# Stacked q and k tiles of a fused attention and feed-forward kernel: written by ScalarE and VectorE instead of copied by DMA

## The edit

ScalarE and VectorE write the high and low parts of q and k of every chunk straight into the stacked tiles. For this each split of 128 partitions becomes two of 64, in some of which the result goes to the other half of the partitions than its input. The upper copy of q is made on VectorE by two copies (`double_q`), after `x1T_low` of the same turn. The tiles `qk0` and `k12` and the ten DMA copies per chunk are gone. `x1T` waits for both halves of a split, the scores for the copies and halves.

```diff
@@ -191,27 +189,6 @@
                     sp.dma_start(xT_in[n % 2][:, k].rearrange("p (b t) -> p b t", b=CB),
                                  xt_v[n][:, k]).then_inc(xT_loaded[n % 2][k], 16)
-
-            def copy(dst, src, done):
-                sp.dma_start(dst.bitcast(F32), src.bitcast(F32)).then_inc(done, 16)
-
-            def stack_q(n):
-                copy(qdup[0:D], qk0[0:D], stacked_q0)
-                copy(qdup[D:P], qk0[0:D], stacked_q0)
-
-            def stack(n):
-                sp.wait_ge(qk_lo, n * 2 - 1)
-                stack_q(n)
-                copy(kst[0][0:D], qk0[D:P, 1], stacked_q0)
-                copy(kst[0][D:P], qk0[D:P, 0], stacked_q0)
-                sp.wait_ge(qk_lo, n * 2)
-                stack_k12(n)
-
-            def stack_k12(n):
-                copy(kst[1][0:D], k12[0:D, 0], stacked_12)
-                copy(kst[1][D:P], k12[0:D, 1], stacked_12)
-                copy(kst[2][0:D], k12[D:P, 1], stacked_12)
-                copy(kst[2][D:P], k12[D:P, 0], stacked_12)
...
@@ -236,13 +213,10 @@
             sp.dma_start(wd_raw[1], w_down[1]).then_inc(wd_in[1], 16)
             load_xT(2)
-            sp.wait_ge(s_done, HEADS)
-            stack(1)
 
             def turn(c):
                 n = c + 1
                 load_xT(n + 2)
-                stack(n + 1)
                 store_y(c - 1)
...
@@ -439,7 +411,13 @@
             def qk_high(n, k, banks=ps_a):
                 act.wait_ge(qk_done, n * 2 + k - 1)
-                high((qk0, k12)[k][:, 0], banks[k][:], qk_hi)
+                if k == 0:
+                    act.wait_ge(s_done, n * HEADS)
+                    high(kst[0][D:P], banks[0][D:P], qk_hi)
+                    high(qdup[0:D, 0], banks[0][0:D], qk_hi)
+                else:
+                    high(kst[1][0:D], banks[1][0:D], qk_hi)
+                    high(kst[2][D:P], banks[1][D:P], qk_hi)
...
@@ -684,9 +662,22 @@
 
             def qk_low(n, k, banks=ps_a):
-                dst = (qk0, k12)[k]
-                dve.wait_ge(qk_hi, n * 2 + k - 1)
-                low(dst[:, 1], banks[k][:], dst[:, 0], qk_lo)
+                done = n * 4 - 4 + 2 * k
+                dve.wait_ge(qk_hi, done + 1)
+                if k == 0:
+                    low(kst[0][0:D], banks[0][D:P], kst[0][D:P], qk_lo)
+                else:
+                    low(kst[1][D:P], banks[1][0:D], kst[1][0:D], qk_lo)
+                dve.wait_ge(qk_hi, done + 2)
+                if k == 0:
+                    low(qdup[0:D, 1], banks[0][0:D], qdup[0:D, 0], qk_lo)
+                else:
+                    low(kst[2][0:D], banks[1][D:P], kst[2][D:P], qk_lo)
+
+            def double_q(n):
+                dve.wait_ge(qk_lo, n * 4 - 2)
+                for part in range(2):
+                    dve.tensor_copy(qdup[D:P, part], qdup[0:D, part].bitcast(F32)).then_inc(q_doubled, 1)
...
@@ -864,6 +855,8 @@
                     qk_low(n + 1, 1)
                 x1T_low(n)
+                if turn_more:
+                    double_q(n + 1)
                 pair_up(c, 1, 2)
...
@@ -1035,6 +1029,7 @@
             x1T_low(0)
             gate_max(1)
+            double_q(1)
             first_turn()
...
@@ -1105,9 +1100,9 @@
                 elif u == 0:
                     pe.wait_ge(v_ready, n * PAIRS + 1)
-                    pe.wait_ge(stacked_q0, n * 64)
+                    pe.wait_ge(q_doubled, n * 2)
                 elif u == 1:
-                    pe.wait_ge(stacked_12, n * 64)
+                    pe.wait_ge(qk_lo, n * 4)
                 if n > 0 and u >= behind:
...
@@ -1152,7 +1147,7 @@
             def x1T(n, k, turn_more=True):
                 if turn_more:
-                    pe.wait_ge(qk_lo, n * 2 + (1 + k))
+                    pe.wait_ge(qk_lo, n * 4 + 2 * (1 + k))
                 pe.wait_ge(x1_ready, n * NT + NT)
                 turn_tiles(x1[n % 3], k, x1T_done)
```

More of the change, by code:

```diff
@@ L88, in seq_postln_kernel @@
         xT_l = sb("xT_l", [P, KT, TOK], F32R)
-        qk0 = sb("qk0", [P, 2, TOK], F32R)
-        k12 = sb("k12", [P, 2, TOK], F32R)
         qdup = sb("qdup", [P, 2, TOK], F32R)
@@ L156, in seq_postln_kernel @@
         qk_done, qk_hi, qk_lo = sem("qk_done"), sem("qk_hi"), sem("qk_lo")
-        stacked_q0, stacked_12 = sem("stacked_q0"), sem("stacked_12")
+        q_doubled = sem("q_doubled")
         v_done, v_ready = sem("v_done"), sem("v_ready")
@@ L253, in _ @@
             load_x(2)
-            stack(2)
             sp.wait_ge(x1_ready, 2 * NT)
@@ L258, in _ @@
                 turn(c)
-            stack(CHUNKS - 1)
             for c in range(CHUNKS - 4, CHUNKS - 1):
@@ L995, in first_turn @@
                 x1T_low(1)
+                double_q(2)
                 pair_up(0, 1, 2)
```

## The program it belongs to

```python
q = x @ Wq
gate = softmax(x @ Wg)
for i in range(3):
    k, v = x @ Wk[i], x @ Wv[i]
    scores = einsum('btd,bsd->bts', q, k) * (decay[i] ** expn * causal)
    blended += gate[..., i:i+1] * einsum('bts,bsd->btd', scores, v)
x = layernorm(x + blended @ Wo * out_scale)
h = silu(x @ w_gate) * (x @ w_up)
y = layernorm(x + keep_2_of_4(h) @ w_down)
```

## Baseline

| | |
|---|---|
| median time | 413.42 us |
| profiled execution's own time | 412.39 us |
| its span | 409.8 us |
| TensorE busy (PE) | 397.4 us, 97% |
| VectorE busy (DVE) | 322.7 us, 79% |
| ScalarE busy (ACT) | 195.1 us, 48% |
| GpSimd busy (POOL) | 150.3 us, 37% |
| granted TensorE clock, mean | 0.997 |
| chain that ended last | PE 86%, DVE 7% |
| waits of TensorE's matmuls, all listed | 7.5 us in 7 waits: on `blhl`, `x`, `still`, `x1T_l`, `hs_l`, `xT_h` and `k` |
| copies into `qdup` and `kst`, by DMA | 14 of 256 KB, 14 and 28 of 128 KB |

### Profiler output for the unedited kernel

How to read it: one execution, slowest core, us unless ns; L and a number is a source line. 1 busy time by engine, 2 the same in 40 slices (tenths; PEclk the granted TensorE clock), 3 DMA queues, 4 the chain that set the end, 5 groups by cost and what they waited for, 6 DMA issues and landing times.

```text
span 409.8 us, 6614 instructions
## 1 busy us (share of the span) xinstructions
PE 397.4 (97%) x2499; PEld 351.5 (86%) x2499; DVE 322.7 (79%) x555; ACT 195.1 (48%) x403; POOL 150.3 (37%) x202
## 2 busy tenths in 40 slices
PE   8978998999999999999999999999999999989995
PEld 4967887889898998889889898989988898878895
DVE  3864789967979588786979679696897968776996
ACT  5745447340854238351573507743284515635542
POOL 2527324042540516322461316504264143625015
PEclk9999999999999999999999999999999999999998
DMA  5973030800037000540008200270004200010003
GB/s 158 316 228 90 0 103 14 218 2 2 1 75 208 2 0 2 141 142 1 2 0 209 75 2 0 42 192 2 0 2 108 73 0 2 0 53 0 2 0 102
DMA packets 19233, 26.31 MB, mean 64 GB/s; under 512 B 1785, under 2 KB 14722, under 8 KB 19202
## 3 DMA queue, kind: packets, MB, share of 16 engines
q1 hardware_dynamic: 18914, 25.64, 22.5%
q10 hardware_dynamic: 288, 0.27, 0.2%
HBM read 12.52 MB, written 4.20 MB: 41 GB/s over the span
## 4 chain that ended last, share of the span: by engine, by line
PE 86%; DVE 7%; POOL 2%; issue 2%; ACT 1%; DMA 1%; POOLq 0%; ACTq 0%; DVEq 0%
PE ps_g L1051 7%; PE ps_g L1052 7%; PE ps_g L1053 7%; PE ps_u L1051 7%; PE ps_u L1053 7%; PE ps_u L1052 7%; PE ps_y L1200 6%; PE ps_y L1202 6%; PE ps_y L1201 6%; PE ps_a L1115 4%; PE ps_a L1052 2%; PE ps_a L1053 2%; PE ps_a L1051 2%; PE ps_a L1132 2%; PE ps_a L1133 2%; PE ps_a L1057 2%
## 5 line engine op out<-in xcount | busy, mean ns | idle before, releaser
L480 ACT ACTIVATE sil_all<-ps_g 128x512 f32<-128x512 f32 x64 | 37.8, 591 | 108.8 <-PE ps_g L1053 108.8
L781 DVE TENSOR_TENSOR h_all<-sil_all,ps_u 128x512 f32<-128x512 f32 x64 | 43.8, 684 | 31.4 <-PE ps_u L1053 26.7
L1200 PE MATMUL ps_y<-wd_h,hs_h 128*128 128x256 f32 x224 | 64.7, 289 | 0.9 <-DVE hs_l L679 0.9
L1202 PE MATMUL ps_y<-wd_h,hs_l 128*128 128x256 f32 x224 | 62.5, 279 | 0.0
L1201 PE MATMUL ps_y<-wd_l,hs_h 128*128 128x256 f32 x224 | 62.5, 279 | 0.0
L486 ACT ACTIVATE habs<-h_all 128x512 f32<-128x512 f32 x64 | 40.1, 626 | 33.3 <-DVE h_all L781 28.2
L1051 PE MATMUL ps_g<-x1T_h,wgu_h 128*128 128x512 f32 x128 | 51.8, 405 | 1.1 <-DVE x1T_l L679 1.1
L1051 PE MATMUL ps_u<-x1T_h,wgu_h 128*128 128x512 f32 x128 | 51.5, 403 | 0.0
L1052 PE MATMUL ps_g<-x1T_l,wgu_h 128*128 128x512 f32 x128 | 50.6, 395 | 0.0
L1053 PE MATMUL ps_g<-x1T_h,wgu_l 128*128 128x512 f32 x128 | 50.5, 395 | 0.0
L1053 PE MATMUL ps_u<-x1T_h,wgu_l 128*128 128x512 f32 x128 | 50.5, 395 | 0.0
(11 more groups left out here) (239 smaller groups left out, 1009.4 us busy)
## 6 DMA issues: line engine op xcount, KB each, us to landing
xT_in<-in_x_t SPq DMA_DIRECT2D x16, 256.0 KB, 4.7
xin<-in_x SPq DMA_DIRECT2D x8, 512.0 KB, 5.5
qdup<-qk SPq DMA_DIRECT2D x14, 256.0 KB, 3.5
kst<-k SPq DMA_DIRECT2D x28, 128.0 KB, 2.7
out_y<-x SPq DMA_DIRECT2D x7, 512.0 KB, 3.6
h_all<-in_w_gu SPq DMA_DIRECT2D x4, 512.0 KB, 7.9
kst<-qk SPq DMA_DIRECT2D x14, 128.0 KB, 3.8
x<-in_w_down SPq DMA_DIRECT2D x1, 512.0 KB, 9.6
```

What stands on the lines that cost most here:

```text
L480: act.activation(sil[m % 2], ps_g[m % 2][:], ACT.Silu).then_inc(sil_ready, 1)
L781: dve.tensor_tensor(h[g][:, m], sil[m % 2], ps_u[m % 2][:], ALU.mult).then_inc(h_ready, 1)
L1200: pe.matmul(dst, hs_h[g][:, m, cols], wd_h[:, g, j], start=opens, stop=False, skip_group_check=True)
L1202: mm = pe.matmul(dst, hs_l[g][:, m, cols], wd_h[:, g, j], start=False, stop=closes, skip_group_check=True)
```

## Measured

New time over old: 1.034, so slower.

The kernel became slower: 426.75 us (median of 4 runs, 425.1 to 428.9) against 413.21 us before (412.32 to 413.76), a ratio of 1.034 with a 95% interval of 1.031 to 1.037, or 13.5 us more. The forecast had the direction, but 9.0 us of it: 426.75 lies above the range of 418.0 to 425.5.

The account below looks back on a forecast made before the run. TensorE, busy 97% of the span, was taken to set the end; 1.2 us at the hand-over plus 0.4 at the mask, 1.6 in six turns, makes 9.6, taken as 9: 422.4 us, range 418.0 to 425.5.

Parts of the forecast that it names:

- No slack at the hand-over of the bank: Turn's end: k's low part finishes at 216.72 us, transposes overwriting its bank are due about 216.73, so any delay stalls TensorE.
- 64 partitions cost as much as 128: VectorE's split halves: an operation on 64 partitions takes 0.68 us against 0.69 us on 128.
- Halves spaced 0.6 us: Each whole subtraction becomes two halves about 0.6 us apart; x1's second transposes come, and TensorE stands still, about 1.2 us.
- The copies 0.7 us back to back, VectorE 1.8 us late: VectorE's two q copies take about 0.7 us together, leaving VectorE about 1.8 us behind and TensorE 1.2.
- Slack of 0.2 us at the first mask of the next turn, and none won back: VectorE, without pause until that mask, has only 0.2 us in hand; costs TensorE a further 0.4 us, not regained later.
- Six turns, and chunk 1 at no cost: Chunks 2 to 7 each pay 1.6 us, 9.6 us in all; chunk 1, prepared during start-up with VectorE pauses, costs nothing.
- hidden slack: Slack the profile rows hide, for which the predicted 9.6 us over six turns was taken as 9.
- That copies in VectorE's pauses might leave TensorE's course alone: Strongest counter-case: delayed copies and halves fall into VectorE's pauses, stacked tiles come sooner, giving 413.2 us; no change had chance 0.05.

## Afterwards

### Why the direction was right and the size was wrong

**The cause.** The change puts work on VectorE at the end of each turn, just ahead of the places where TensorE, busy for 97% of the span before, needs VectorE's results: the two subtractions that give the low parts of q and k become four of 64 partitions, and two copies of q follow. The ten DMA copies per chunk that go away were in none of TensorE's listed waits. With VectorE's halves alone in the old kernel the time was 423.77 us against 412.78 us beside it, with its two copies alone 417.95 us, and with the new kernel's copies given back to the DMA queue 422.72 us; all of it together took 426.75 us against 413.21 us.

**No slack at the hand-over of the bank: right.** The prediction took it that TensorE stands still as soon as the split of k ends later. The transposes of x1 overwrite the bank that holds k, and they had been due at the moment its split was finished. After the change they wait for the split in every turn, 9.2 us over six turns, and that wait stays when the copies leave VectorE (8.1 us).

**64 partitions cost as much as 128: right.** The halves take 0.68 to 0.69 us each, as the whole subtraction did.

**Halves spaced 0.6 us: wrong, and this is the step that failed.** The prediction took the spacing from full operations that follow each other on the same partitions, and the hand-over was to come 1.2 us later. Measured, it comes 1.55 us later. An operation that starts on other partitions than the one before it began only after that one had ended: the first half of q to the second 0.73 us, the first half of k to the second 0.72 us, where two whole subtractions in a row were 0.61 us apart. The first half of k was put off in the same way behind the operation ahead of it, on all partitions, 1.24 us from start to start (222.43 to 223.67) against 1.15 before (214.89 to 216.04), which the prediction did not count. These three make up the 0.35 us to within 0.01. With the subtraction simply done twice on all partitions the kernel took 419.71 us, with the halves 423.77 us. The row that the prediction used for the length of a half showed it already: that half started at 9.90 us, and the copy that followed it on other partitions at 10.62 us, 0.72 us later, not 0.6.

**The copies 0.7 us back to back, VectorE 1.8 us late: too low for the same reason.** (The prediction's own terms, 1.2 and 0.7, make 1.9 and not 1.8.) The copies themselves are 0.34 us apart, but the first waits for the end of the subtraction before it, and the minimum after them for the end of the second. Together they put VectorE off by about 0.9 us, and its whole lag is 2.42 us.

**Slack of 0.2 us at the first mask of the next turn, and none won back: right in the sum, but not in the place.** VectorE is 2.42 us late at that mask too, and the turn is 2.18 us longer, so 0.24 us were in hand. With the copies alone the turn grew by 0.67 us, which is 0.91 less 0.24. The extra wait after the hand-over was sized at 0.4 us and is 0.63 (2.18 - 1.55). The prediction had all of it at the mask. In the trace a load of the next turn's gate and up products waits for VectorE some 3.5 us ahead of that (235.56 against 239.10 us) and takes 0.35 us of it, and the mask takes the other 0.28; the mask, which comes last, still sets the sum.

**Six turns, and chunk 1 at no cost: right but for 0.4 us.** Six times 2.18 us are 13.1 us, and 0.4 us come ahead of the first turn's transposes. That the change causes these 0.4 us is not shown: in the profiled executions of the four kernels tried beside it the same point came 0.5 to 2.0 us later than before the change, and each is one execution. The forecast of 9 us was six times 1.6 less 0.6 for hidden slack that did not exist. The missing 0.58 us per turn (2.18 - 1.6) in six turns make 3.5 us, the 0.6 and the 0.4 the rest of the 4.5 us by which it fell short. Of the 0.58 us, 0.35 come from the spacing at the hand-over and 0.23 from the wait behind it.

**That copies in VectorE's pauses might leave TensorE's course alone: did not come true.** VectorE is busy for only 79% of the span, but it had no pause between the low parts of x1, after which the copies stand, and the first mask of the next turn (0.04 us at most between two operations). After the change it does stand idle for 0.65 us between the two low parts of x1, waiting for ScalarE; whether the copies would cost less there was not tried.

### What to carry to other kernels

Here a split by partitions doubled the time of an operation on VectorE, and each change of start partition cost another 0.1 us or so: it may pay to put work on the same partitions side by side, which was not tried. Before work is moved from a DMA queue that nobody waits for to an engine with idle time, look at where in the turn that idle time lies; a lag put in just ahead of a hand-over to the bottleneck is paid in every turn. When durations are summed, take the spacing from a pair of rows whose operations change partitions as the new ones will.

### What the runs showed of the hardware

In the pairs read here VectorE overlapped the end of an operation with the start of the next only where both started on the same partitions. After the change, a subtraction that reads partitions 64 to 127 and writes 0 to 63, followed by one on 0 to 63: 0.73 us from start to start; that one, followed by an operation on all partitions, which also starts at 0: 0.60 us; two copies that both read from 0 and write from 64: 0.34 us, and from the second of them to the minimum that starts at 0 about 0.45 us. The Trainium skill has a model of this in "VectorE: DVE Perf Modes", section "Two Vector instructions with no wait between them": an instruction is held until every earlier one has finished if an input or the output starts in another quarter of the partitions than the last one in that memory. The trace agrees in all of these pairs: 0.73 us held against 0.60 us not held for the subtractions, about 0.45 against 0.34 us for the copies.

ScalarE did alike, from its timeline after the change:

```profile
220.48 0.59 ACT L398 ACTIVATE kst<-ps_a 64x512 fp32r<-64x512 f32 x1 [1.85 <-PE ps_a L1048]
221.09 0.60 ACT L398 ACTIVATE qdup<-ps_a 64x512 fp32r<-64x512 f32 x1
221.59 1.08 ACT L489 ACTIVATE x<-xin,shift,rstd 128x256 f32<-128x256 f32 x2
```

From a half on partitions 64 to 127 to one on 0 to 63 it takes 0.61 us, and from that to an operation that also starts at 0 only 0.50 us. It cost no time of TensorE's that the trace shows: the second half of q was ready at 221.69 us, before VectorE had ended the first at 221.79, and the halves of k began to be ready about 0.5 us before VectorE came to the first of them (222.58 + 0.59 against 223.67 us).
